# Mamba, ternary FFN and attention stages: order of GpSimd's helpers, place of a gate, extra products of zeros

## What was changed

On GpSimd the low part of B and C, dt's three steps and u stand ahead of the same slot's two hc products instead of behind them. VectorE's gate moves from slot 2 of the next block to slot 3. TensorE gets products of the zeros behind x with the identity, written to banks that are not in use yet, at the heads of Mamba, the two ternary stages and attention.

```diff
--- before.py
+++ after.py
@@ -83,6 +83,11 @@
         last = dve.bn_aggr(mv[:, t, :], stats[:, t, :])
     return last
 
+
+
+def products_of_zeros(pe, n, out, x, ident):
+    for _ in range(n):
+        pe.matmul(out, ident[:], x[:, TOKENS:TOKENS + BLK], start=True, stop=True)
 
 
 class Returned:
@@ -913,7 +918,11 @@
                                 passes(U[:, n % 4, :], v, k, a, xh[:, a, :], xl[:, a, :], True, True)\
                                     .then_inc(s_up, 1)
                             if k == after:
+                                if back:
+                                    products_of_zeros(pe, 1, Y[:, 0, :], x, ident)
                                 norm_T(0, 1)
+                                if back:
+                                    products_of_zeros(pe, 4, Y[:, 0, :], x, ident)
                         else:
                             n = first_prod[s, a] + k
                             bank_free(pe, i, n)
@@ -951,7 +960,11 @@
                 def pair(i, first=False):
                     for a in range(2):
                         if first and a == 0:
+                            if back:
+                                pe.wait_ge(s_wsp, 2)
+                            products_of_zeros(pe, 12 if back else 2, Y[:, 0, :], x, ident)
                             norm_T(0, 0)
+                            products_of_zeros(pe, 2, Y[:, 0, :], x, ident)
                             pe.wait_ge(s_wsp, 2)
                         stage(i, 0, a, after=SECOND_T if first and a == 0 else None)
                         if not first:
@@ -1468,6 +1481,8 @@
                 for b in range(-1, NB + 1):
                     uses = uses_of(b)
                     if b == -1:
+                        pe.wait_ge(s_wh, 2)
+                        products_of_zeros(pe, 11, BX[:, 0, :], x, ident)
                         pe.wait_ge(s_pad, 4)
                     if b == 0:
                         pe.wait_ge(s_pre, 3)
@@ -1475,6 +1490,7 @@
                         rows(0, 1)
                     for v in range(NS):
                         if (b, v) == (-1, 1):
+                            products_of_zeros(pe, 2, BX[:, 0, :], x, ident)
                             pe.wait_ge(s_wl, 2)
                         if (b, v) == (-1, 5):
                             pe.wait_ge(s_ld, 16 * len(LOADS))
@@ -1708,7 +1724,7 @@
                             returned(n)
                             if group:
                                 statistics(GROUPS[group])
-                        if v == BEHIND and b > 0 and (b - 1) % 4 in (2, 3):
+                        if v == BEHIND + 1 and b > 0 and (b - 1) % 4 in (2, 3):
                             gate(b - 1)
                         if slot_of(b, 2, "T")(v):
                             c = place(uses[v - 2][2])[2]
@@ -1800,6 +1816,31 @@
                             fetch(1)
                         if (b, v) in ROOTS:
                             root(ROOTS[b, v])
+                        if slot_of(b, 2, "xp")(v):
+                            tb = uses[v - 2][2]
+                            pool.wait_ge(s_Oa, through("A", b, v - 2))
+                            lo = slice(0, 2 * NS)
+                            pool.tensor_tensor(bcs[lo, tb % 4, :], dbl[lo, tb % 2, :],
+                                               bcs[lo, tb % 4, :].bitcast(F32), ALU.subtract).then_inc(s_bcs, 1)
+                        if b >= 0 and slot_of(b, 6, "dt")(v):
+                            _, part, tb = uses[v - 6]
+                            pool.wait_ge(s_dt, 2 * tb + part + 1)
+                            pool.tensor_tensor(u[:, tb % 2, part, :], dt[:, tb % 2, part, :], xs[:, tb % 4, part, :],
+                                               ALU.mult).then_inc(s_u, 1)
+                        if b >= 0 and slot_of(b, 5, "dt")(v):
+                            _, part, tb = uses[v - 5]
+                            pool.wait_ge(s_sr, 2 * tb + part + 1)
+                            pool.wait_ge(s_co, 2 * tb + part + 1)
+                            pool.tensor_tensor(dt[:, tb % 2, part, :], rl[:, part, :], um[:, part, :],
+                                               ALU.subtract).then_inc(s_dt, 1)
+                        if b >= 0 and slot_of(b, 4, "dt")(v):
+                            _, part, tb = uses[v - 4]
+                            pool.wait_ge(s_um, 2 * tb + part + 1)
+                            pool.tensor_tensor(um[:, part, :], um[:, part, :], ee[:], ALU.subtract).then_inc(s_co, 1)
+                        if b >= 0 and slot_of(b, 3, "dt")(v):
+                            _, part, tb = uses[v - 3]
+                            pool.wait_ge(s_ln, 2 * tb + part + 1)
+                            pool.tensor_tensor(rl[:, part, :], rl[:, part, :], ln[:], ALU.add).then_inc(s_sr, 1)
                         if has_scan(b):
                             for h in range(HALF):
                                 G = b * UB + 2 * v + h
@@ -1809,33 +1850,6 @@
                                 s, span, _ = window(b, G % UB)
                                 pool.tensor_tensor(hc[:, G % HCRING, :], H[:, s, span], cb[:, v % RING, :],
                                                    ALU.mult).then_inc(s_hc, 1)
-                        if slot_of(b, 2, "xp")(v):
-                            tb = uses[v - 2][2]
...
-                        if b < 0:
-                            continue
-                        if slot_of(b, 6, "dt")(v):
-                            _, part, tb = uses[v - 6]
-                            pool.wait_ge(s_dt, 2 * tb + part + 1)
-                            pool.tensor_tensor(u[:, tb % 2, part, :], dt[:, tb % 2, part, :], xs[:, tb % 4, part, :],
...
         ph.clear()
 
 def attention(nc, tag, x, ident, w):
@@ -2127,6 +2141,8 @@
                     G = i * GROUPS + g
                     uses = slot_uses(stage, g)
                     for v in steps(stage):
+                        if v < -4:
+                            products_of_zeros(pe, {-7: 3, -6: 3, -5: 1}[v], PV[:], x, ident)
                         if v == -5:
                             pe.wait_ge(s_pre, 2)
                         for j in range(GH):
```

## What the kernel has to compute

```python
x = x + 0.5 * moe(layernorm(x))        # 8 experts, top 2
x = x + mamba(layernorm(x))            # forward and reverse direction
x = x + 0.5 * moe(layernorm(x))
x = x + 0.5 * ternary_ffn(layernorm(x))
x = x + attention(layernorm(x))        # causal, 16 heads of 8
x = x + 0.5 * ternary_ffn(layernorm(x))
# mamba, one direction:
xz = h @ in_proj_w.T;  x, z = xz[..., :256], xz[..., 256:]
x = silu(causal_depthwise_conv(x, conv_w, conv_b))         # 4 taps
x_dbl = x @ x_proj_w.T                                     # dt rank 8, B 16, C 16
dt = softplus(x_dbl[..., :8] @ dt_proj_w.T + dt_proj_b)
h_t = exp(dt_t * A) * h_{t-1} + (dt_t * x_t) * B_t         # 256 channels x 16 states
y_t = sum_n(h_t * C_t) + x_t * D
return (y * silu(z)) @ out_proj_w.T
```

## Where the time went without the edit

| What | Value |
|---|---|
| PE busy | 2434.5 us (85%) |
| VectorE (DVE) busy | 2187.9 us (76%) |
| ScalarE (ACT) busy | 1736.8 us (60%) |
| GpSimd (POOL) busy | 1443.0 us (50%) |
| Mamba's scans, L1673, two forms | 312.9 us and 297.2 us, 256 each, 1268 and 1206 ns |
| Mamba's BX, L1697 | 309.2 us, 256, 1214 ns |
| Mamba's hc, L1810 | 619.9 us, 512, 1232 ns |
| four records of L1465 in a row (two float32 products of 512 columns) | 1.88 us at the full granted clock, 3.57 us at about half |
| granted TensorE clock, 320 to 340 us (Mamba's head) | 0.51, PE busy 5.06 of 20 us |
| granted TensorE clock, 1620 to 1640 us (first ternary head) | 0.50, PE busy 1.11 of 20 us |
| granted TensorE clock, 1940 to 1960 us (attention's head) | 0.59, PE busy 14.10 of 20 us |
| granted TensorE clock, 2600 to 2620 us (second ternary head) | 0.50, PE busy 8.26 of 20 us |

### One profiled run, no edit

The page is one execution under the profiler, slowest core; times in us unless marked ns, Lnnn a source line. Parts: engine busy times, 40 slices in busy tenths (PEclk is TensorE's granted clock), DMA queues, the critical chain, the costliest instruction groups (busy, mean ns, idle before and its releaser), DMA issues. The chain is left out here.

```text
span 2876.4 us, 35676 instructions
## 1 busy us (share of the span) xinstructions
PE 2434.5 (85%) x10516; PEld 1579.8 (55%) x10516; DVE 2187.9 (76%) x4237; ACT 1736.8 (60%) x3055; POOL 1443.0 (50%) x1514
## 2 busy tenths in 40 slices
PE   7888477877878888877788589988999999997999
PEld 5766343443334433325666467865555555545887
DVE  7778489989999999997787645547877777755444
ACT  5666476657656665644666435544776767764555
POOL 2466579988887988874266560013332333310000
PEclk8999799989999999999899789997999999998999
DMA  2246322322222222221145410000000000001000
GB/s 85 57 126 123 90 63 75 84 70 73 71 74 71 77 75 71 76 74 57 38 129 127 96 50 1 1 15 1 1 1 1 1 1 1 1 1 41 8 8 15
DMA packets 99497, 146.06 MB, mean 51 GB/s; under 512 B 13036, under 2 KB 50540, under 8 KB 99124
## 3 DMA queue, kind: packets, MB, share of 16 engines
q1 hardware_dynamic: 82196, 98.60, 12.0%
q0 software_dynamic: 16608, 44.78, 7.1%
q10 hardware_dynamic: 512, 0.53, 0.1%
HBM read 124.98 MB, written 18.87 MB: 50 GB/s over the span
## 5 line engine op out<-in xcount | busy, mean ns | idle before, releaser
L1810 POOL TENSOR_TENSOR a_hc<-a_H,a_cb 128x512 f32<-128x512 f32 x512 | 619.9, 1232 | 122.2 <-DVE a_H L1673 104.6
L1465 PE MATMUL a_Y<-a_hc,ident 128*128 128x512 f32 x1024 | 496.4, 608 | 3.6 <-POOL a_hc L1810 2.9
L2166 ACT ACTIVATE a_pt<-a_W 128x512 f32<-128x512 f32 (+3 forms) x768 | 346.0, 496 | 200.2 <-PE a_W L2066 196.4
L1591 ACT ACTIVATE a_dA<-a_dt,a_aneg 128x512 f32<-128x512 f32 x512 | 345.4, 716 | 200.5 <-DVE a_H L1673 99.9
L1697 DVE TENSOR_TENSOR a_BX<-a_u,a_BX 128x1024 f32<-128x1024 f32 x256 | 309.2, 1214 | 22.9 <-PE a_BX L1399 11.6
L1673 DVE TENSOR_TENSOR_SCAN a_H<-a_dA,a_H,a_BX 128x512 f32<-128x512 f32 x256 | 312.9, 1268 | 3.6 <-ACT a_dA L1591 3.6
L1465 PEld LDWEIGHTS a_Y<-a_hc,ident 128*128 128x128 f32 x1024 | 197.8, 195 | 194.0 <-issue 149.9
L2389 POOL TENSOR_SCALAR_AFFINE_SELECT a_pt<-a_pt 128x512 f32<-128x512 f32 x128 | 92.0, 719 | 419.6 <-ACT a_pt L2166 419.6
L1399 PE MATMUL a_BX<-a_bcs,a_sel 128*128 128x512 f32 x256 | 160.2, 626 | 166.7 <-DVE a_H L1673 133.1
L1673 DVE TENSOR_TENSOR_SCAN a_H<-a_dA,a_BX 128x512 f32<-128x512 f32 x256 | 297.2, 1206 | 0.7 <-POOL a_hc L1810 0.7
L2252 DVE CUSTOM_DVE_ANT_0 a_masked<-a_W,a_mask 128x384 f32<-128x384 f32 (+3 forms) x512 | 232.0, 487 | 79.8 <-PE a_W L2053 77.8
(11 more groups left out here) (328 smaller groups left out, 5681.5 us busy)
## 6 DMA issues: line engine op xcount, KB each, us to landing
a_cb<-a_crow SPq DMA_DIRECT2D x256, 256.0 KB
m_orows<-m_yt SPq DMA_DIRECT2D x46, 256.0 KB
t_wst<-ternary_w SPq DMA_DIRECT2D x22, 256.0 KB, 2.8
m_xrows<-m_xn SPq DMA_DIRECT2D x16, 256.0 KB, 2.3
m_xg<-m_xrows,m_gidx POOLq DMA_INDIRECT x184
out<-x SPq DMA_DIRECT2D x8, 256.0 KB, 2.3
m_wg<-moe_ws SPq DMA_DIRECT2D x2, 516.0 KB, 4.7
a_hc<-mamba_conv_rows SPq DMA_DIRECT2D x1, 1024.0 KB, 5.0
```

Of the source, the lines that this page charges most:

```text
L1465: pe.matmul(Y[:, h, :], ident[:], hc[:, g % HCRING, :], start=False, stop=v == NS - 1).then_inc(s_y, 1)
L1591: act.activation(dA[:, G % ARING, :], dt[:, b % 2, h, :], ACT.Exp, scale=aneg[:, d, h, v:v + 1]).then_inc(s_dA, 1)
L1810: pool.tensor_tensor(hc[:, G % HCRING, :], H[:, s, span], cb[:, v % RING, :], ALU.mult).then_inc(s_hc, 1)
L2166: act.activation(pt[:, u % PR, 0:BLK - r * P], W[:, 3 + u % 3, 0:BLK - r * P], ACT.Exp).then_inc(s_exp, 1)
```

## On the chip

The edit hardly moved the run time (+0.29%).

The kernel after took 2892.72 us (median of 42 runs, 2879.05 to 2911.15), the kernel before 2883.2 us (42 runs, 2874.29 to 2898.11). The ratio is 1.0029, 95% interval 1.0019 to 1.0040: about 8 us slower, where 16 us faster had been forecast. The profiled execution of the kernel after has a span of 2887.2 us, 10.8 us more than before.

A forecast was written before the change was run, and what follows sets the result against it. VectorE was taken to set the pace in Mamba. Gains of 7 us (u) and 11 us (gates) less 4 us (TensorE) gave 14 us; with 2 us from the heads, 16 us less: 2869 us, range 2856 to 2882.

The forecast's parts named there:

- the price of the later gate for TensorE: Mamba: the later gate frees Y later and TensorE's next rows for BX stand behind it; 0.5 us at eight gates, 4 us.
- The rival that the prediction named: Mamba: BX rows 2 us late at eight borders, scans 1 us at sixteen; 32 against 18 us, 2899 us; slower 0.05.
- The gate's own gain: Mamba: one slot later, three of the gate's four waits for Y go, about 11 us; the fourth keeps its wait.
- The gain from an earlier u: Mamba's block borders: u ready about 2.5 us sooner, so BX stops waiting for it; 7 of 9.0 us gone.
- The heads: Products of zeros: 3 us gained in Mamba's head and the first ternary head, 0 elsewhere, some lost later; 2 us.

## Review

### Why the prediction was wrong

The main cause of the loss is the gate's later place. With the gate alone moved, the kernel took 2875.17 us against 2862.54 us, 12.6 us slower; with it put back in the changed kernel the time was 0.3% below the kernel before instead of 0.3% above, about 17 us apart. The forecast was 16 us faster, with a chance of 0.71 for faster by over 0.3%; the 0.3% slower that came lies on the border between "within 0.3%" (0.24) and slower (0.05).

- **The step that failed is the price of the later gate for TensorE.** For the rows that TensorE makes late behind a later gate the prediction charged 0.5 us at each of eight gates, 4 us in all. VectorE's waits for these rows grew from 0.5 to 24.2 us (16.5 at slot 5 of blocks 3, 7, 11, 15, and 7.6 at slots 5 and 6 of blocks 4, 8, 12, before rounding), so the term was 23.7 us. The gate frees Y, and TensorE, in order, has to open Y (make its first products) and add the first h*C before it makes the row that VectorE needs at slot 5. In block 7 of the kernel before those steps took 5.7 us from the gate's end (807.85) until the row was ready (813.56), and VectorE's BX needed the row 7.5 us after the gate (815.31). With the gate one slot later VectorE needs it 4.1 us after the gate (812.43 to 816.51), so the row is 1.6 us late by subtraction alone. The trace of the kernel before holds the numbers for this, but the prediction did not lay the two times side by side.
- **A second part of that price is TensorE's clock.** Behind its wait of 3.7 us for the gate in block 7 TensorE stood at the level of 1.2 GHz (granted clock 0.50 over 812.49 to 816.28 us; 1.00 over the opening of Y in the kernel before, 807.9 to 811.6): the eight records that open Y took 5.4 to 6.8 us in blocks 3, 7, 11, 15, where they had taken 3.7 us in blocks 3, 7 and 11 (5.4 us in 15). That is 1.4 to 2.3 us of each wait; in block 7 the 2.3 us and the 1.6 us above make up 3.9 of the 4.04 us waited. This share is read from the rows; no run changed the clock alone.
- **The rival that the prediction named was the right mechanism.** It said that the later gate holds TensorE, whose rows come 2 us late at eight borders (16 us; 23.7 came), and that scans wait for their ring behind h*C (16 us; 5.6 came). It ended at 2899 us and was given too little weight. With the row of slot 5 issued ahead of opening Y, slot 5 waited for nothing and the changed kernel's stretch from first BX to last gate fell from 964.2 to 956.5 us; 15.3 us of waits stood at slot 6 instead. That makes TensorE's order the cause of the waits at slot 5; the work ahead of the next row stays.
- **The gate's own gain was right.** 11 us were forecast from three gates; their idle fell from 10.8 to 0.6 us. The loss is made where the gate had not waited. With the gate late only at the blocks where it had waited for Y, the stretch was 945.8 us, against 950.1 us, and the kernel's time did not change (ratio 0.9998, 0.9984 to 1.0012): no loss, and at most a small gain.
- **The gain from an earlier u was right, and what it costs was left out of the sum.** 7 us were forecast, 7.6 us came (10.1 to 2.6, before rounding). But with GpSimd's order changed alone the kernel took 2864.45 us against 2862.54 us, no difference: scans waited 5.5 us more for h*C and VectorE's twelve adds of returned rows took 7.2 us more. The prediction mentioned the scans only in its rival and the adds nowhere; in the changed kernel they took 5.6 and 5.0 us.
- **The heads were right in size and sign, not in place.** 2 us were forecast, 4 us came (ratio 0.9988, 0.9978 to 0.9998, with the products of zeros alone). The prediction put 3 us at Mamba's head and the first ternary head and nothing at the others; in that run's trace these two were 1.4 and 0.6 us shorter and the last ternary stage 2.9 us. Nothing was gained in attention, where they take 3.85 us in a place where 2.18 us were free.

In the changed kernel the terms sum up over Mamba's body as -7.6 (u), -10.2 (gates), +23.7 (slots 5 and 6), +5.6 (scans), -2.8 (other BX) and +5.0 (adds), 13.7 us, against 14.1 us measured and 14 us less forecast for Mamba. The heads and the ternary stages give back 7.5 us of it (1.4 in Mamba's head, 3.6 in the first ternary stage, 2.5 in the last). What is left, 6.6 us, is near the 8 us measured. The profile after also has 3.4 us less before Mamba's first transposes and 7.6 us more between Mamba's last gate and the first ternary transposes, where the kernels do not differ. The second stretch took 312 to 333 us over all profiles, but 312 to 313 us in four kernels that ran on one chip, one of them with all three parts of the change, so the 7.6 us are not put down to the change.

### What to carry to other kernels

Before an operation that frees a buffer is moved later, write down two times for the engine that refills the buffer: from the release to the next result that somebody needs, and from the release to that need. Here 5.7 us stood against 7.5 us: 1.8 us were free, and the move took 3.4 us of them. Where the release had waited anyway the move cost nothing here; elsewhere look first at what the refilling engine issues behind it. Taking away a wait gains its length only if nothing behind it then waits for something that the move makes late.

### What the runs showed of the hardware

VectorE's add x + ring, both inputs and the output in SBUF, takes 0.69 us, but 5.31 us (at 511.72 in the kernel after) and 5.66 us (at 441.81 with only GpSimd's order changed) when GpSimd works without a break beside it. In both cases it ended 0.6 us after the last operation of GpSimd's run. In the kernel before, no add took over 1.86 us: there a GpSimd run had only one operation left (a_um, to 452.79) when that add began at 451.49, and the add again ended 0.6 us after it. BX and the scans, with an input in PSUM, kept 1.21 to 1.24 and 1.19 to 1.29 us throughout the kernel after. The Trainium skill, "SBUF — State Buffer", section "SBUF: two separate sides", says that VectorE and GpSimd share a port pair by an exclusive lock, taken by a VectorE operation with two SBUF inputs against a GpSimd operation that reads SBUF, that whichever starts first keeps it for the whole instruction, and that the loser blocks fully. The trace agrees with the blocking, but not in two points: the add stood through four of GpSimd's operations in a row, not one, and by its record it had begun 0.15 us before the first of them (511.72 against 511.87) and lost all the same.

Behind an idle 3.71 us TensorE opened Y at the level of 1.2 GHz (granted clock 0.50 over 812.49 to 816.28 us): a pair of float32 records of 512 columns took 2.08 us, against 1.12 us behind an idle 0.24 us at granted clock 1.00, and a later pair was faster again (1.58 us). So long an idle stretch was not needed: with the row of slot 5 put ahead of opening Y, TensorE stood 2.53 us, made the row, stood 0.38 us, and the first pair took 2.08 us too.

With products of zeros in front of it, the head of the first ternary stage began at 2.4 GHz (granted clock 1.00 over 1655 to 1660 us): its first products took 0.39 us. In the kernel before, the granted clock was 0.50 until 1643.4 us and the products took 0.63 us, and 0.39 us only from 1643.9 us on.
